# Attention with a routed feed-forward layer on one core: the row maximum first in VectorE's step, one more step of lag for norm, gates and routing, and pad rows loaded without bounds checks

## What was changed

Four edits. On DVE the row maximum stands first in the step, ahead of `residual(i-2)`. Norm, gates and routing go one step later: `normed_rows(i-3)` first in ACT's step, `normed_transposed(i-3)` behind the transposes of the probabilities, `tokens_t` and `gates(i-4)` with the gates behind `queries`; choice, masks and places of a group come 4, 5 and 6 steps after its last tile for every group. POOL issues its scatters at the head of a step, those of tiles 0 to 7 within the loop, where it was tiles 0 to 9 at the end of a step; the rest follow in the drain. The peaks are transposed into the bank of the queries, so `ranks` no longer waits for them. In the drain, the counts and places of the last group stand ahead of a shared item on PE and DVE, and the pad loop loads its counts without bounds.

```diff
-SCATTERS = {9: (0,), 10: (1,), 11: (2,), 12: (3,), 13: (4, 5), 14: (6, 7), 15: (8, 9)}
-SHARED_SPLIT = {13: (0, 1), 15: (2, 3)}
+SCATTERS = {10: (0,), 11: (1,), 12: (2, 3), 14: (4, 5), 15: (6, 7)}
+SHARED_SPLIT = {12: (0, 1), 14: (2, 3)}
-PROJECTED = (7, 11, 12, 14, 16, 16)
+PROJECTED = (8, 12, 14, 15, 16, 16)
-RANK_COL, PEAK_COL = DIM, DIM + P
+RANK_COL, PEAK_COL = DIM, DIM
+CHOICE, MASKS, PLACES = 4, 5, 6
...
-                n_rows = sp.value_load(counts_i[0:1, e:e + 1], min_val=0, max_val=TOKENS)
+                n_rows = sp.value_load(counts_i[0:1, e:e + 1])
...
             for i in range(TILES):              # POOL
-                if live(i - 2):
-                    norm_scale(i - 2)
+                for t in SCATTERS.get(i, ()):
+                    scatter(t)
                 parts = parts_at(i)
                 for n in parts[:2]:
                     low_part(n)
+                if live(i - 2):
+                    norm_scale(i - 2)
                 if live(i + 1):
                     query_scale(i + 1)
                 for n in parts[2:]:
                     low_part(n)
-                for t in SCATTERS.get(i, ()):
-                    scatter(t)
+            scatter(8)
             norm_scale(TILES - 2)
+            scatter(9)
             scatter(10)
+            norm_scale(TILES - 1)
             scatter(11)
-            norm_scale(TILES - 1)
...
             for i in range(TILES):              # ACT
                 if live(i - 3):
-                    tokens_t(i - 3)
-                high_parts(i)
+                    normed_rows(i - 3)
+                if live(i - 4):
+                    tokens_t(i - 4)
+                high_parts(parts_at(i)[:2])
                 for t in SHARED_SPLIT.get(i, ()):
                     shared_high(t)
-                if live(i - 3):
-                    logits(i - 3)
                 peaks(i)
-                if live(i - 2):
-                    normed_rows(i - 2)
+                high_parts(parts_at(i)[2:])
                 exponentials(i, 0)
                 exponentials(i, 1)
...
+                if live(i - 4):
+                    logits(i - 4)
...
             for i in range(TILES):              # DVE
-                if live(i - 2):
-                    residual(i - 2)
-                    residual_mean(i - 2)
-                    residual_variance(i - 2)
                 dve.wait_ge(s["s_ps"], i + 1)
...
                 dve.tensor_reduce(v3(row_max[:, :], 4)[:, :, 0:HEADS_PER_BANK], score_view,
                                   axis=AXX, op=ALU.max).then_inc(s["maxed"], 1)
-                placing = placed_in(i)
+                if live(i - 2):
+                    residual(i - 2)
+                    residual_mean(i - 2)
+                    residual_variance(i - 2)
+                placing = group_ending(i - PLACES)
...
+                g = group_ending(i - MASKS)
+                if g is not None:
+                    route_masks(g)
...
             hidden(2)
+            route_choice(last)
             shared_added(0)
-            route_choice(last)
             h_low(1)
             route_masks(last)
-            shared_added(1)
-            hidden(3)
-            step_b(2)
             dve.wait_ge(s["counts_ps"], 1)
...
             placed(last)
+            shared_added(1)
+            hidden(3)
+            step_b(2)
...
                 scores(i)                       # PE
                 if live(i - 1):
                     attended(i - 1, 0, VALUE_SPLIT)
-                if live(i - 3):
-                    gates(i - 3)
                 peaks(i)
...
                 if live(i + 1):
                     queries(i + 1)
-                if live(i - 2):
-                    normed_transposed(i - 2)
+                if live(i - 4):
+                    gates(i - 4)
                 pe.wait_ge(s["exped"], 2 * i + 1)
                 probs_transposed(i, 0, 4)
                 if live(i - 1):
                     attn_transposed(i - 1)
                 pe.wait_ge(s["exped"], 2 * i + 2)
                 probs_transposed(i, 4, CHUNKS)
+                if live(i - 3):
+                    normed_transposed(i - 3)
                 if live(i - 1):
                     projected(i - 1)
...
             attended(TILES - 1)                 # PE, drain
+            gates(TILES - 4)
+            ranks(len(GROUPS) - 3)
+            normed_transposed(TILES - 3)
+            gate_up(0, shared)
...
             down(1, shared)
+            ranks(len(GROUPS) - 1)
+            counted()
             hidden_transposed(2)
             gate_up(4, shared)
-            ranks(len(GROUPS) - 1)
-            counted()
             down(2, shared)
```

More of the change, by code:

```diff
@@ L94, in group_ending @@
     return None
-def placed_in(i):
-    for g, (first, n) in enumerate(GROUPS):
-        if first + n - 1 + (5 if n == 4 else 4) == i:
-            return g
-    return None
+CHOICE, MASKS, PLACES = 4, 5, 6
 def group_of(t):
@@ L484, in probs_out, with high_parts @@
                 copied(probs_t[:, BANK * g:BANK * g + n], bank[TURNED_BANK[g]][:, 0:n], "pt_ps", 3 * i + g + 1, "pt_out")
-            def high_parts(i):
-                for n in parts_at(i):
+            def high_parts(parts):
+                for n in parts:
                     act.wait_ge(w_in[n % STAGES], 16 * (n // STAGES + 1))
@@ L575, in _ @@
                 probs_out(i, 2)
-            tokens_t(TILES - 3)
+            tokens_t(TILES - 4)
+            normed_rows(TILES - 3)
             act.activation(silu_table[:, :], silu_table[:, :], ACT.Silu)
@@ L580, in _ @@
             shared_high(5)
+            tokens_t(TILES - 3)
+            silu(0)
             normed_rows(TILES - 2)
+            copied(attn_t[:, :], a_b[:, 0:DIM], "at_ps", TILES, "at_out")
             logits(TILES - 3)
-            silu(0)
-            copied(attn_t[:, :], a_b[:, 0:DIM], "at_ps", TILES, "at_out")
             tokens_t(TILES - 2)
@@ L777, in _ @@
                     stats_first(i + 1)
+                g = group_ending(i - MASKS)
+                if g is not None:
+                    route_masks(g)
+                if live(i + 1):
                     query_low(i + 1)
@@ L788, in _ @@
                     placed(placing)
-                g = group_ending(i - 4)
-                if g is not None and GROUPS[g][1] == 4:
-                    route_masks(g)
-                g = group_ending(i - 3)
+                g = group_ending(i - CHOICE)
                 if g is not None:
                     route_choice(g)
-                    if GROUPS[g][1] == 2:
-                        route_masks(g)
                 for t in SHARED_SPLIT.get(i, ()):
@@ L859, in step_b @@
                     shared_added(n)
-            before_last, last = len(GROUPS) - 2, len(GROUPS) - 1
+            before, before_last, last = range(len(GROUPS) - 3, len(GROUPS))
             residual(TILES - 2)
@@ L864, in _ @@
             residual_variance(TILES - 2)
+            route_masks(before)
             divided(TILES - 1)
+            ranks_picked(before)
+            placed(before)
             shared_low(4)
@@ L994, in peaks @@
                 pe.wait_ge(s["maxed"], t + 1)
-                pe.transpose(a_b[:, PEAK_COL:PEAK_COL + P], row_max[:, :], ident[:, :]).then_inc(s["peak_ps"], 1)
+                pe.transpose(q_b[:, PEAK_COL:PEAK_COL + P], row_max[:, :], ident[:, :]).then_inc(s["peak_ps"], 1)
             def shifted(t):
@@ L1060, in ranks @@
                 pe.wait_ge(s["x1_done"], PROJECTED[g])
-                need(pe, s["peak_out"], min(first + n + (5 if n == 4 else 4), TILES))
                 w = n * EXPERTS
@@ L1114, in _ @@
                 shifted(i)
-                g = placed_in(i)
+                g = group_ending(i - PLACES)
                 if g is not None:
@@ L1186, in _ @@
             attended(TILES - 1)
+            gates(TILES - 4)
+            ranks(len(GROUPS) - 3)
+            normed_transposed(TILES - 3)
+            gate_up(0, shared)
+            pe.wait_ge(s["rank_read"], len(GROUPS) - 2)
+            attn_transposed(TILES - 1)
             gates(TILES - 3)
-            gate_up(0, shared)
-            attn_transposed(TILES - 1)
+            projected(TILES - 1)
             normed_transposed(TILES - 2)
-            projected(TILES - 1)
+            gate_up(1, shared)
             gates(TILES - 2)
-            gate_up(1, shared)
             hidden_transposed(0)
```

2 lines of the change are left out of this document (1 added, 1 removed).

## What the kernel has to compute

```python
x = x + attn(layernorm(x), ctx)              # q, k, v, softmax over 77 keys, w_o
xf = layernorm(x)
scores = sigmoid(xf @ gate_w.T)
_, sel = top_k(scores + expert_bias, 2)      # expert choice per token
routed = xf[token] * score                   # rows sorted by expert
out_r  = (silu(routed @ w1[e].T) * (routed @ w3[e].T)) @ w2[e].T * score
shared = silu(xf @ sw1.T) * (xf @ sw3.T) @ sw2.T
x = x + shared + sum of the two out_r rows of each token
```

## The kernel as it stood

| | us |
|---|---|
| median of three runs (lowest, highest) | 318.74 (315.86, 319.36) |
| the profiled execution, its own time | 317.56 |
| its span | 315.8 |
| loop over tiles: step 0 begins, step 15 ends | 11.34, 149.20 |
| drain, to the first transposes of an expert list | 149.20 to 181.36 |

### Profiler output for the unedited kernel

How to read it: one execution, slowest core, us unless ns; L and a number is a source line. 1 busy time by engine, 2 the same in 40 slices (tenths; PEclk the granted TensorE clock), 3 DMA queues, 4 the chain that set the end, 5 groups by cost and what they waited for, 6 DMA issues and landing times.

```text
span 315.8 us, 6558 instructions
## 1 busy us (share of the span) xinstructions
PE 286.9 (91%) x1976; PEld 251.3 (80%) x1976; DVE 190.4 (60%) x709; ACT 165.4 (52%) x402; POOL 140.0 (44%) x231
## 2 busy tenths in 40 slices
PE   8688999999999998998998199999999999999940
PEld 7477988988988887887886189999888888988830
DVE  1647435366656657663678356667666666654557
ACT  2246677577767644357343035666666555555310
POOL 8004546656667734646655002333333433333520
PEclk9999879799999999985999789999999999999975
DMA  6279523333341010212114232333333333211876
GB/s 222 20 190 387 146 80 90 100 102 100 102 111 43 34 36 35 70 41 97 70 51 154 87 85 69 103 112 110 103 103 112 107 102 107 85 56 62 304 266 228
DMA packets 27324, 35.37 MB, mean 112 GB/s; under 512 B 8123, under 2 KB 18619, under 8 KB 27291
## 3 DMA queue, kind: packets, MB, share of 16 engines
q1 hardware_dynamic: 20688, 24.69, 25.8%
q0 software_dynamic: 3408, 9.41, 8.4%
q10 hardware_dynamic: 3195, 0.85, 1.2%
HBM read 22.07 MB, written 12.87 MB: 111 GB/s over the span
## 4 chain that ended last, share of the span: by engine, by line
PE 72%; DVE 8%; DMA 4%; POOL 4%; ACT 4%; issue 4%; SPq 3%; DVEq 0%; ACTq 0%; POOLq 0%
PE psum L950 13%; PE psum L952 12%; PE psum L951 12%; PE psum L1020 8%; PE psum L956 8%; PE psum L974 4%; PE psum L1009 4%; PE psum L1036 4%; POOL lists L404 3%; ACT probs L478 2%; PE psum L1003 2%; SPq L318 1%; PE psum L1054 1%; DMA value_rows<-hid 1%; DMA lists<-rows,dest 1%
## 5 line engine op out<-in xcount | busy, mean ns | idle before, releaser
L442 POOL DMA_INDIRECT results<-probs_t,place x39 | 37.5, 961 | 80.5 <-ACT probs_t L548 80.5
L1020 PEld LDWEIGHTS psum<-vals,probs_t 128*128 128x128 f32 x320 | 39.4, 196 | 3.6 <-issue 2.6
L1020 PE MATMUL psum<-vals,probs_t 128*128 128x51 f32 x320 | 40.9, 276 | 0.6 <-DVE vals L608 0.6
L413 POOL TENSOR_TENSOR w_lo<-w_stage,w_hi 128x256 fp32r<-128x256 f32 x54 | 37.8, 731 | 0.0
L404 POOL DMA_INDIRECT lists<-rows,dest x32 | 32.0, 999 | 12.9 <-issue 7.8
L950 PE MATMUL psum<-w_lo,h_hi 128*128 (+1 forms) x110 | 32.1, 292 | 4.3 <-DVE h_lo L820 4.2
L950 PE MATMUL psum<-w_lo,x_hi 128*128 (+1 forms) x82 | 35.7, 435 | 0.0
L533 ACT ACTIVATE act_s<-psum,share 128x256 f32<-128x256 f32 x39 | 18.5, 475 | 31.9 <-PE psum L952 31.9
L820 DVE TENSOR_TENSOR h_lo<-psum,h_hi 128x256 fp32r<-128x256 f32 x55 | 23.3, 423 | 19.6 <-ACT h_hi L464 19.5
L952 PE MATMUL psum<-w_hi,x_hi 128*128 (+1 forms) x82 | 32.4, 395 | 0.0
L951 PE MATMUL psum<-w_hi,x_lo 128*128 (+1 forms) x82 | 32.2, 392 | 0.0
(11 more groups left out here) (162 smaller groups left out, 684.9 us busy)
## 6 DMA issues: line engine op xcount, KB each, us to landing
w_stage<-in_ffn SPq DMA_DIRECT2D x27, 256.0 KB, 2.7
probs<-lists SPq DMA_DIRECT2D x39, 131.0 KB, 2.1
w_hi<-results SPq DMA_DIRECT2D x7, 512.0 KB, 6.4
out_x<-resid SPq DMA_DIRECT2D x7, 256.0 KB, 2.2
lists<-pad_rows SPq DMA_DIRECT2D x9, 131.0 KB, 2.2
x_t<-in_xt SPq DMA_DIRECT2D x1, 896.0 KB, 9.4
resid<-in_x SPq DMA_DIRECT2D x1, 896.0 KB, 11.2
x_t<-in_xt SPq DMA_DIRECT2D x1, 768.0 KB, 5.8
```

Of the source, the lines that this page charges most:

```text
L413: pool.tensor_tensor(w_lo[:, to], w_stage[:, of], w_hi[:, to].bitcast(F32), ALU.subtract).then_inc(s["split_lo"], 1)
L442: pool.indirect_dma_start(results, bass.IndirectOffsetOnAxis(ap=place[:, j:j + 1], axis=0), y_rows[:, cols(par)], None).then_inc(b_out[par ...
L1020: last = mm(o_b[:, head_base(c) * HV:(head_base(c) + VHEADS) * HV], probs_t[:, cols(c, P)], vals[:, cols(batch * CHUNKS + c, VHEADS * HV)] ...
```

## Timing with the edit

Run time went down by 4.9%.

The changed kernel takes 299.69 us (median of four runs, 298.06 to 300.35), the kernel before 317.30 us beside it (315.47 to 319.36): a ratio of 0.951, 95% interval 0.946 to 0.957. The profiled execution took 299.08 us with a span of 297.3 us, against 317.56 and 315.8 before.

What follows compares the result with a forecast made beforehand. PE was taken to bound the loop through work, waits and low clock, and SP's pad loop the drain. From the profiled 317.56 us, 10.9 (loop) and 2.0 (drain) were subtracted, giving 304.7 us; range 300.5 to 311.5 us.

Steps and rivals of the forecast that it cites:

- the rival in which no fall stays: Whole kernel: no clock falls in the loop, pads alone decide the drain, full clock after the list wait; 301.0 us, chance 0.12.
- The loop's term: Steps 2 to 15: 12.5 us over the floor, less 1.6 for one remaining clock fall, so 10.9 us saved.
- the drain's: From the loop's end to the first list: list load starts 2.0 us earlier, bounds 0 and 2.6.
- I take one of them, 1.6 us: Clock falls in steps 3, 5 and 14, where PE did not wait: one was expected to stay, costing 1.6 us.
- Fourteen steps at the floor take 14 x 7.90: Loop steps 2 to 15: each takes at least step 11's 7.90 us, 110.6 in all, since no matmul goes.
- The waits: PE's waits in steps 2, 12, 13 and 15, 3.69 us together, were counted as gone.
- Nothing on PE waits for the residual early: DVE's step: the residual's 1.35 us can go behind the maximum, its bank being next needed some 3 us on.
- The slower rival: Loop: a transpose row longer by the gates makes the clock fall in nearly every step, up to 325.5 us; chance 0.03.
- cancel: Drain: earlier counts and the extra work received from the loop offset each other, -0.5 to +0.5 us.
- The pad loop's 2.3 us: SP in the drain: count loads without bounds save 0.29 us for each of eight experts; bounds 1.4 to 3.6 us.
- What is late next is the table: Drain: DVE's table, ending 4.0 us before the pads land, comes about 2 us later, limiting the gain to 2.0 us.
- the pad loop gains nothing: Drain rival: two SP instructions go but scatters or table land last; 306.7 us, no separate chance given.

Runs made afterwards that it cites:

- e8: The changed kernel run again without any edit: 299.99 us, ratio 0.948 to the kernel before.
- e1: Changed kernel with gates(i-4) back between the two parts of attended, ahead of the peaks: 305.48 us, ratio 0.965 to the kernel before.
- e2: Kernel before with gates(i-3) moved behind the queries and ACT's logits behind the copy of the queries: 313.96 us, ratio 0.995.
- e4: Changed kernel with normed_transposed(i-3) back ahead of the transposes of the probabilities: 304.11 us, ratio 0.962 to the kernel before.
- e3: Changed kernel with the residual and its statistics ahead of the row maximum on DVE again: 302.16 us, ratio 0.952 to the kernel before.
- e9: Kernel before with the row maximum first in DVE's step and the peaks in the bank of the queries: 318.90 us, ratio 1.017.
- e10: Changed kernel with POOL's scatters of the loop at the end of a step again: 310.45 us, ratio 0.990 to the kernel before.
- e6: Changed kernel with counts and places of the last group behind the shared items again: 301.31 us, ratio 0.953 to the kernel before.
- e12: Changed kernel with the bounds of the eight count loads put back: 300.95 us, ratio 0.956 to the kernel before.
- e5: Kernel before with the bounds of the eight count loads left out: 314.32 us, ratio 0.994.
- e7: Changed kernel with ten shared items ahead of the expert items in place of nine: 296.28 us, ratio 0.936 to the kernel before.
- e11: e7 with the gates of step 15 behind the first transposes of the probabilities: 296.81 us, ratio 0.948 to the kernel before.

## Afterwards

### Why the prediction was right or wrong

**The total** lies 5.0 us under the forecast of 304.7, 0.8 under the low end of the range and nearest to the rival in which no fall stays (301.0). The bound, PE with its waits and falls, was read rightly. The loop's term was mis-sized, 15.6 us where I had 10.9; the drain's was right in its sum, 2.1 for 2.0, and wrong in its parts.

**The loop's 4.7 us** are three things. "I take one of them, 1.6 us": none came in the profiled execution (one in that of e8, in step 15, behind a wait), and e1 and e2 show from both sides that the gates' place decides it where PE does not wait; the row needed no other member taken out. "Fourteen steps at the floor take 14 x 7.90": steps 2, 3 and 15 have no gates, no `normed_transposed` or no queries and take 21.96 us together in place of 23.7, which is 1.74. In steps 2 and 3 this is work that goes to the drain: the prediction has it arrive there ("a gates group, a transposes pair, a `ranks`") and did not take it off the loop. The other eleven steps take 85.54 us in place of 86.90, 1.36 less, since the floor fell to 7.76. I took the floor for fixed because no matmul goes; but e1 (7.83) and e4 (7.85 in most steps) show that the order of the same matmuls is worth 0.07 and 0.09 us in each step; why, no run shows.

**The waits** went as forecast: 0.27 us are left. The residual fits into DVE's wait for `attended`. But I credited the maximum's place with those of steps 2 and 13, and the profile of e3 gives it only that of step 2 (1.12 us): the other stays away without it, by the lag or another of the edits that e3 keeps. In the kernel before, the maximum first alone does harm (e9): "Nothing on PE waits for the residual early" holds in the changed kernel, where the normed row comes a step later, and not there. That the slots' waits for landed scatters "also get a full step" was right, and e10 gives the price if they don't.

**The slower rival**, a clock that falls because of a longer row of transposes, did not happen: gates, transposes of the probabilities, of attended and of the normed rows stand in one row from 99.51 to 101.44, and the clock is 1.00 in every step from 3 to 14. The Trainium skill ("TensorE: Matmul & The Clock Gate", Part 4: PE-mode transpose) says that a transpose does not count as busy in the way a matmul does. No run here shows a fall that begins in such a row while PE is fed.

**The drain.** That the counts' move and the extra drain work "cancel" was wrong: the counts came 1.6 us earlier (and in e6, without the move, 2.5 later than that). The pad loop's 2.3 us were right: from the first count to the last pad's issue 7.82 us in place of 10.07. Together the last pad is issued 3.9 us earlier. In this execution its landing, 3.51 us in place of 1.82, took 1.7 of this back, but that is not what sets the list: "What is late next is the table" came out within 0.3 us. The table ends 26.8 us behind the loop's end in place of 25.3, 1.6 later where I had about 2, and in e8, where the pads landed before it, the list came no earlier. So the sum came out because the table bounds it, with one of its parts wrong. PE's wait for the first list is 1.66 us, where I had some 3. The rival "the pad loop gains nothing" is true in part here (0.8 us in e12), though e5 shows 2.0 where nothing else was late.

**Left as it was**, rightly: the half clock behind the list. It and the wait are worth 2.7 us by the profile of e7, 3.7 by the medians.

### What to carry to other kernels

Before counting the steps that one engine bounds as a fixed floor, ask what each matmul's place in the row does: a short piece moved out of a row of thin work can end falls of the clock that no wait explains, and the order of the same matmuls can change the length of every step. Edits of a schedule depend on each other: the gates' move was worth 1.5 us in the kernel before (e2) and 5.5 beside the other edits (e1), and the maximum first cost 1.2 us there (e9) and gained 1.6 to 2.2 here (e3). So a term should be put on the set, and the single edits tried from both kernels. When several things end at nearly the same time, the gains on them don't add: cover the wait with other work, as e7 does, in place of shortening what it waits for.

### What the runs showed of the hardware

The last pad transfer, of 131 KB, landed later in the runs in which it follows closely on POOL's scatters. Where the last scatter had ended 3.8 to 4.0 us before the last pad was issued (before, e2, e9, e12), the pad landed in 1.8 to 2.1 us; where it had ended 0.7 to 1.8 us before (the other ten profiled executions), in 2.3 to 3.6 us. Within these ten the distance does not decide: at 1.6 to 1.8 us it was 3.5 us in the changed kernel, e7 and e11, and 2.3 to 2.5 us in e1, e3, e4 and e8; what does stays open. The four runs with the long distance are also those with the bounds, where SP issues the pads 1.3 us apart and not 1.0, so the scatters and the pads ahead can't be told apart as the cause by the last pad alone. That they share the 16 DMA engines is what the Trainium skill says ("DMA: Bandwidth & Descriptors", Queues, rings and completion order: each engine takes turns between the queues that have work, a packet at a time); the runs do not contradict it, and show no more than the delay, of 0.2 to 1.7 us.

Four matmuls with eight moving columns each, 0.43 us in a step of 7.8, decided in e1 over three falls of the clock of 1.6 us each. Behind waits it is less regular: the wait of 1.11 us in step 2 was followed by a fall in the kernel before, and those of 1.10 us in e2 and 1.12 us in e3 were not. In which steps it falls differs between executions, so that a single profile gives the number of falls only roughly.
